# Two query/key projections ahead of the first attention scores in a fused graph-attention and feed-forward kernel

## The edit

Scores now follow their projection by two turns instead of one (LAG 1 to 2), so stage 2 has one turn more. Queries get a third buffer and keys a second one, both in slots of the transposed input (hT) that are read no more. The first mask tile is merged in turn 1; the tables are read back after the slabs of pair 2 instead of pair 1; the gamma fetches are spread anew over the turns (25 as before). Turn 8 takes 5 of the first 6 output slices, and turn 9 takes the sixth.

```diff
-G_STAGE1, G_VALUES, G_PAIRS = (1, 3, 4, 4, 4, 4, 4, 3), (2, 1, 2, 1, 2, 1, 2, 1), (4, 2, 3, 3, 3, 3, 4, 3)
+G_STAGE1, G_VALUES, G_PAIRS = (1, 3, 4, 4, 4, 4, 4, 3), (2, 1, 2, 1, 2, 1, 2, 1), (4, 0, 3, 3, 3, 4, 4, 4)
-LAG = 1
+LAG = 2
 TURNS = PAIRS + LAG + 1
...
+        q2_hi, q2_lo = [*(t[:] for t in q2_hi), hT_hi[:, KO - 2]], [*(t[:] for t in q2_lo), hT_lo[:, KO - 2]]
+        k2_hi, k2_lo = [k2_hi[0][:], hT_hi[:, KO - 1]], [k2_lo[0][:], hT_lo[:, KO - 1]]
+
+        def queries_keys(i):
+
+            return (q2_hi[i % 3], k2_hi[i % 2]), (q2_lo[i % 3], k2_lo[i % 2])
...
-                if i == 1:
+                if i == 2:
 
                     sp.wait_ge(slab_done, STAGE1)
                     for n, till in ((0, 1), (1, NT)):
...
-                    wait(eng, scored, (i - 2 + j) * 6 + 6)
-                    a.activation(qk_hi[i % 2][j][:], bank[BANK_PROJ + j][:, 0:N], ACT.Identity,
+                    wait(eng, scored, (i - 3 + j) * 6 + 6)
+                    a.activation(queries_keys(i)[0][j], bank[BANK_PROJ + j][:, 0:N], ACT.Identity,
...
                 if i == 0:
                     split_pair(0)
+                if i == LAG - 1:
                     make_mask(0)
...
-                if f >= PAIRS - 2:
+                if f >= PAIRS - 1 - LAG:
                     pv_low(f)
...
-                elif i == PAIRS:
+                elif part < (PAIRS - LAG - 1 if i == PAIRS else 1):
 
                     for y in range(2):
-                        out_part(y, (part,))
+                        out_part(y, (part if i == PAIRS else PAIRS - LAG - 1,))
```

More of the change, by code:

```diff
@@ L148, in gnn_ffn_kernel @@
         edges.close()
-        qk_hi = [[sb("q2_hi0", [P, N], F32R, pairs), sb("k2_hi", [P, N], F32R, pairs)]]
-        qk_lo = [[sb("q2_lo0", [P, N], F32R, pairs), sb("k2_lo", [P, N], F32R, pairs)]]
+        q2_hi = [sb(f"q2_hi{u}", [P, N], F32R, pairs) for u in range(2)]
+        q2_lo = [sb(f"q2_lo{u}", [P, N], F32R, pairs) for u in range(2)]
+        k2_hi, k2_lo = [sb("k2_hi", [P, N], F32R, pairs)], [sb("k2_lo", [P, N], F32R, pairs)]
         pv_tail = sb("pv_tail", [P, N], F32, pairs)
@@ L154, in gnn_ffn_kernel @@
         pT_lo = [sb(f"pT_lo{h}", [P, NT, N], F32R, pairs) for h in range(2)]
-        qk_hi.append([sb("q2_hi1", [P, N], F32R, pairs), qk_hi[0][1]])
-        qk_lo.append([sb("q2_lo1", [P, N], F32R, pairs), qk_lo[0][1]])
         pairs.close()
@@ L902, in project_out @@
                 if i < PAIRS:
-                    low_of((qk_lo[i % 2][j][:], qk_hi[i % 2][j][:]), STAGE1 + 2 * i + j + 1, j,
+                    highs, lows = queries_keys(i)
+                    low_of((lows[j], highs[j]), STAGE1 + 2 * i + j + 1, j,
                            bias[:, 3 + j, i:i + 1]).then_inc(proj_lo_made, 1)
@@ L1170, in score @@
                 at = slice(n * P, (n + 1) * P)
-                (q_hi, k_hi), (q_lo, k_lo) = qk_hi[p % 2], qk_lo[p % 2]
+                (q_hi, k_hi), (q_lo, k_lo) = queries_keys(p)
                 for l, r, first, last in ((q_hi, k_hi, True, False), (q_hi, k_lo, False, False),
```

## The program it belongs to

```python
h = layernorm(x)
q, k, v = h @ wq.T + bq, h @ wk.T + bk, h @ wv.T + bv
q2, k2, v2 = q @ wiq.T + biq, k @ wik.T + bik, v @ wiv.T + biv   # 16 heads of 64
mask = full((N, N), -inf).at[src, dst].set(softplus(w)[edge_type - 1])  # 12672 edges, last one wins
attn = softmax(q2 @ k2.T / 8 + mask)
x = x + (attn @ v2) @ wo.T + bo
h = relu(layernorm(x) @ ternary(W1).T + b1)
x = x + h @ ternary(W2).T + b2
```

## Where the time went without the edit

| | before |
|---|---|
| time, median of 3 | 520.69 us |
| profiled execution's own time | 518.37 us |
| its span | 516.6 us |
| PE busy | 470.4 us (91%) |
| DVE busy | 337.3 us (65%) |
| ACT busy | 316.8 us (61%) |
| POOL busy | 200.8 us (39%) |
| mean granted TensorE clock | 0.978 |

### Its profile

The page is one execution under the profiler, slowest core; times in us unless marked ns, Lnnn a source line. Parts: engine busy times, 40 slices in busy tenths (PEclk is TensorE's granted clock), DMA queues, the critical chain, the costliest instruction groups (busy, mean ns, idle before and its releaser), DMA issues.

```text
span 516.6 us, 8148 instructions
## 1 busy us (share of the span) xinstructions
PE 470.4 (91%) x2611; PEld 363.8 (70%) x2611; DVE 337.3 (65%) x792; ACT 316.8 (61%) x547; POOL 200.8 (39%) x171
## 2 busy tenths in 40 slices
PE   0969899999999389999999989979999999999992
PEld 0969899999889368889998768755555555555550
DVE  4849377666654388778787776677575756565642
ACT  7444587776767247777987754155757575656551
POOL 4777767777776227446545630001011000000001
PEclk9979999999999789999999999999999999999997
DMA  7973999999997672554555363006657666656513
GB/s 280 357 279 130 368 399 389 373 320 328 358 349 252 196 285 115 204 180 147 204 201 179 109 245 124 0 20 225 221 189 213 192 207 196 212 193 214 192 41 122
DMA packets 37732, 113.75 MB, mean 220 GB/s; under 512 B 7174, under 2 KB 11340, under 8 KB 37708
## 3 DMA queue, kind: packets, MB, share of 16 engines
q1 hardware_dynamic: 34540, 113.41, 62.9%
q0 software_dynamic: 3168, 0.06, 0.4%
HBM read 108.82 MB, written 4.62 MB: 220 GB/s over the span
## 4 chain that ended last, share of the span: by engine, by line
PE 58%; DMA 17%; issue 7%; DVE 6%; POOL 6%; ACT 3%; SPq 1%; POOLq 0%; ACTq 0%
PE bank L1261 16%; PE bank L1294 16%; DMA mask_table<-value,cell 13%; PE bank L1067 6%; PE bank L1068 5%; PE bank L1069 5%; POOL mask_table L423 5%; PE bank L1204 3%; PE bank L1176 3%; PE bank L1187 3%; DMA stream<-in_ffn_slabs 2%; DMA hT_lo<-mask_table 1%; DMA rows_i<-in_edge_rows 1%; DVE mask_n L848 1%; ACT probs L574 1%
## 5 line engine op out<-in xcount | busy, mean ns | idle before, releaser
L423 POOL DMA_INDIRECT mask_table<-value,cell x99 | 108.8, 1099 | 38.9 <-issue 26.0
L934 DVE SCALAR_TENSOR_TENSOR tern<-stream,thr,sgn 128x1024 f16<-128x1024 f32 x64 | 79.5, 1280 | 20.1 <-PE bank L1294 18.4
L1261 PE MATMUL bank<-h_hi,tern 128*128 128x384 f16 (+2 forms) x272 | 83.6, 317 | 2.6 <-DVE h_lo L1001 2.6
L527 ACT ACTIVATE stream<-stream 128x1024 f32<-128x1024 f32 x64 | 67.5, 1057 | 30.1 <-DMA stream<-in_ffn_slabs 29.9
L1261 PE MATMUL bank<-h_lo,tern 128*128 128x384 f16 (+2 forms) x272 | 83.6, 317 | 0.0
L554 ACT ACTIVATE sgn<-stream,thr 128x1024 f16<-128x1024 f32 x64 | 69.8, 1133 | 2.4 <-DVE thr L924 2.4
L1067 PE MATMUL bank<-hT_hi,w_hi 128*128 128x384 f32 x184 | 62.9, 342 | 6.8 <-DVE w_lo L755 6.8
L1068 PE MATMUL bank<-hT_lo,w_hi 128*128 128x384 f32 x184 | 62.5, 340 | 0.0
L1069 PE MATMUL bank<-hT_hi,w_lo 128*128 128x384 f32 x184 | 62.4, 339 | 0.0
L1294 PE MATMUL bank<-tern,act_hi 128*128 128x512 f16 x192 | 57.3, 379 | 1.1 <-DVE act_lo L1032 1.1
L1294 PE MATMUL bank<-tern,act_lo 128*128 128x512 f16 x192 | 57.3, 379 | 0.0
(11 more groups left out here) (161 smaller groups left out, 969.2 us busy)
## 6 DMA issues: line engine op xcount, KB each, us to landing
stream<-in_ffn_slabs SPq DMA_DIRECT2D x128, 512.0 KB, 4.4
raw<-in_w_slabs SPq DMA_DIRECT2D x56, 512.0 KB, 4.5
probs<-key_scratch SPq DMA_DIRECT2D x11, 576.0 KB, 7.4
mask_table<-zeros SPq DMA_DIRECT2D x4, 576.0 KB, 8.1
mask_table<-value,cell POOLq DMA_INDIRECT x99, 5.5
xs<-in_x SPq DMA_DIRECT2D x3, 512.0 KB, 4.8
out<-xs SPq DMA_DIRECT2D x6, 256.0 KB, 2.2
hT_lo<-mask_table SPq DMA_DIRECT2D x2, 384.0 KB, 5.2
```

What stands on the lines that cost most here:

```text
L423: g.indirect_dma_start(out=tables[t], out_offset=bass.IndirectOffsetOnAxis(ap=cell[:, c:c + 1], axis=0), in_=value[:, c:c + 1], in_offset= ...
L527: a.activation(stream[:, g % 4], stream[:, g % 4], ACT.Abs, accum_out=gacc[:, g:g + 1]).then_inc(gamma_done, 1)
L934: v.scalar_tensor_tensor(out=tern[:, m, u], in0=stream[:, 2 * m + u], scalar=thr[:, m:m + 1], in1=sgn[:, m, u], op0=ALU.is_gt, op1=ALU.min ...
L1261: ins = t_.matmul(bank[BANK_HID + u][:, at], tern[:, 0, u, ko * P:(ko + 1) * P], h[:, ko, at], start=(ko == 0 and part == 0), stop=(ko == ...
```

## Forecast, written ahead of the run

Stage 2 was taken as bound by TensorE once running, its start by the mask. Thin turn 2.8 us, turn 8 perhaps 1 us, less about 0.7 for the later mask: about 3.1 us gained, so 517.6 us, range 513.5 to 520.8.

## On the chip

New time over old: 1.0087, so slower.

The changed kernel takes 524.0 us (median of 6 runs, 522.82 to 525.39) where the kernel before, run beside it, takes 519.96: a ratio of 1.0087, 95% interval 1.0054 to 1.0120. It is slower. The profiled execution took 523.88 us, with a span of 522.1 us against 516.6.

A forecast was written before the change was run, and what follows sets the result against it.

The forecast's parts named there:

- TensorE idles over 8 us before the first scores, and the projection of pair 1 fills it: Start of stage 2: TensorE idles 8.25 us until k_lo of pair 0; pair 1's projections need about that long.
- The first mask tile comes 0 to 1.5 us later, its merge taking what it took: Mask ahead of the first scores: estimated 0 to 1.5 us later; the sum counts about 0.7 us for it.
- The later table read: Table read before the first mask tile: now stands behind another slab, estimated 0 to 1.5 us later.
- Steady turns keep 15.25 us: Steady turns of stage 2: their starts stay 15.25 us apart, so scores run in the old rhythm.
- The extra, thin turn takes 12.5 us instead of 15.25, a gain of 2.8 us: Last turn, without projection or slabs: 12 to 13 us replaces a steady turn of 15.25, gaining 2.8 us.
- Turn 8, lighter for TensorE, gives 1 us back: Turn without projections, 17.84 us before: lighter for TensorE, it may give 1 us back.
- The clock gained in the gap is mostly lost again: Gap before the first scores, granted clock 0.68 before: TensorE reaches full clock there, but that gain is mostly lost again.
- The strongest way to the other side: Reordered slabs and GpSimd's splits delay mask or pair 2 by 4 us, thin turn 15 us: about 524 us; slower 0.10.

## Looking back

### Why the prediction was wrong

The forecast was a gain of some 3 us, to 517.6, with 72 chances in 100 of faster; the kernel went from 519.96 to 524.0 us. The main cause: the time from here on follows the first masked scores, not TensorE's projections, and the change made the first masked score 6.2 us later, while nothing behind it paid back: from there to the feed-forward block both kernels take 156.1 us in the profiled executions, and the extra turn took 15.5 us where 12.5 was forecast. The projections that the change put into TensorE's idle gap weren't on the path. That a late mask alone costs this much is shown in the kernel before; what the changed kernel would take with its whole mask on time was not measured.

- *TensorE idles over 8 us before the first scores, and the projection of pair 1 fills it.* Right. From 169 to 180 us TensorE was busy for 10.78 of 11.00 us after, at a granted clock of 1.00, and for 2.75 before, at 0.70. But the idle time only moved: from 180 to 190 us it was busy for 4.39 us, and its longest wait there was 5.6 us, for the first masked scores.
- *The first mask tile comes 0 to 1.5 us later, its merge taking what it took.* This step failed, twice. Counted from the low half of pair 0's queries, the merge started 3.64 us later, and it took 6.62 us instead of 2.43. The longer merge is contention: its copies have GpSimd's slab splits beside them, which the change drew forward from 185.87 us to 173.69. It is shown from both sides for the length of the merge. In the kernel before, idle repeats of such a split beside the merge made it 7.67 us long and the kernel 0.83% slower (0.52 to 1.15%), as much as the change. In the changed kernel, splits of 32 instead of 1024 columns made it 2.46 us; the kernel then took 523.56 us, 1.0070 to the kernel before (1.0042 to 1.0099), as other waits for the mask and its probabilities took its place. The Trainium skill, on the page "SBUF — State Buffer", section "Who interferes with whom", says that a VectorE instruction with two SBUF inputs contends with a GpSimd instruction that reads SBUF, since its second input comes through an interface that both share. The trace agrees: two copies took 3.38 us beside such work and 1.22 us without.
- *The later table read.* It stands on the sync queue behind the second slab of pair 2, which waits until VectorE has split the second slab of pair 1. So its first transfer was issued at 172.06 us instead of 168.19. In the profiled execution that didn't yet hold up the merge: its chain of waits goes through the last scatter, which was issued 2.2 us later counted from the same point and took 3.97 us to land instead of 2.62, and only then could the last read of the first tile go. But the order would have held the merge up as well: in the run with the splits cut, the last scatter was 2.7 us earlier than in the kernel before, and the merge still started as late as in the change, behind the slabs. With the splits whole and the slabs' bytes cut to an eighth the merge started 0.43 us sooner; with both cut and an early scatter, 1.12 us sooner, still 2.5 us later than before. Taking the old order back made TensorE wait 12.8 us for the slabs of pair 2 and the kernel took 533.3 us. Two paths of about the same length thus end at the merge, and no run took both away. Why the last scatter was later was not isolated either.
- *Steady turns keep 15.25 us.* Right: VectorE's first low halves in two steady turns of the changed kernel start 15.26 us apart.
- *The extra, thin turn takes 12.5 us instead of 15.25, a gain of 2.8 us.* This failed, and it was the term that carried the forecast: it took 15.53 us. The estimate added VectorE's work and a little for the hand-overs. VectorE was busy for 11.92 us of it, TensorE for 11.04, ScalarE for 7.95; none of them bounds it. The chain of waits goes through all three in turn: a score, its masking, its exponential, the low halves, the norms, the transposes. With the output slice taken out of it, it still took 15.33 us. That this chain is about as long as TensorE's work in a steady turn is read from the trace; no run shortened one link of it.
- *Turn 8, lighter for TensorE, gives 1 us back.* It didn't: 17.85 us after, 17.84 before. ScalarE's output slabs stand in it as before; TensorE was busy for 14.32 us of it, so a lighter load on TensorE had nothing to shorten.
- *The clock gained in the gap is mostly lost again.* Right in sign, and too kind. The low clock moved: TensorE had a granted clock of 0.70 and little to do in 169 to 180 us before; after, it had 0.70 in 190 to 200 us, where it was busy for 9.36 of 10 us, and 0.83 in the thin turn. Its busy time grew from 470.4 to 474.1 us. This isn't needed for the slowdown: with the idle splits in the kernel before, TensorE's busy time stayed at 470.7 us, and that kernel was as slow.
- *The strongest way to the other side: the reordered slabs and splits hold up the mask by 4 us and the thin turn lasts 15 us, about 524 us.* This way is the one that was taken, but that its sum met 524.0 is partly luck: the thin turn took 15.5 us, while the first masked score was 6.2 us later and not 4, and the profiled executions are 5.5 us apart where the medians are 4.0. The profile before already had what made it likelier than it was given: the first mask tile as the last thing the scores waited for, and GpSimd idle for 13.7 us around it, so that whatever the change started there would run beside the merge:

```profile
185.87 1.04 POOL L432 CAST w_hi<-raw 128x1024 fp32r<-128x1024 f32 x1 [13.70 <-PE bank L1069]
```

Had the mask not been held up, the change would hardly have paid either; this is argued and not shown. With the slab loads of pair 2 and the splits both cut small, the first masked score was 0.94 us behind the kernel before, and the kernel took 522.46 us, a ratio of 1.0064 (1.0035 to 1.0094) to the kernel before; but its second mask tile was merged 1.5 us later than there. What speaks against a gain is the way behind the mask: from the first values product to the feed-forward block the kernel before took 134.64 us, the changed one 135.50, and the one with loads and splits cut 135.58. The 2.8 us that the thin turn was to save would have to stand there.

### What to carry to other kernels

Idle time of the busiest engine is worth filling only if that work stands between the last releaser and the end; here the gap ended with the mask, and work done in it shortened nothing behind it that the runs could show. Before an engine's work is moved into another's quiet stretch, look at what runs on VectorE and GpSimd there: here two copies on the critical path that take 1.2 us alone took 3.4 beside a split. A turn freed of some engine's work need not be shorter, as the thin turn here wasn't, so follow the chain of waits through one turn, and don't add up busy times.

### What the runs showed of the hardware that was not expected

VectorE's predicated copies between SBUF tensors took about three times as long while GpSimd worked on whole slabs: two copies of 128x384 took 3.38, 3.75 and 3.88 us beside GpSimd's subtract or cast and 1.20 to 1.23 us without. GpSimd lost less: its subtract of 128x1024 took 2.53 instead of 2.40 us, its cast 1.38 instead of 1.04.

It goes the other way too, for scatters. The issue of an indirect transfer on GpSimd takes 0.97 us; issued just after VectorE had started a split (a subtract with both inputs in SBUF), it took 1.91 us. Timelines of VectorE and GpSimd in the changed kernel:

```profile
170.36 1.22 DVE L918 TENSOR_TENSOR w_lo<-raw,w_hi 128x1024 fp32r<-128x1024 f32 x1 [0.33 <-ACT w_hi L575]
```

```profile
170.51 1.91 POOL L430 DMA_INDIRECT mask_table<-value,cell  x1 [0.30 <-issue]
```

The same pair is seen at 170.76 (VectorE) and 170.92 us (GpSimd, 1.92 us) with the slab loads cut, and at 167.40 and 167.53 us (1.94 us) with loads and splits cut. Not every overlap costs as much: in the kernel before, an issue at 168.35 us, 0.80 us after such a split had started, took 1.27 us, and one at 153.83 us, 0.06 us after, took 2.01. The split shown above ran in the kernel before at 179.10 us, after the last scatter; the change drew it forward onto the scatters. No run was made to isolate what that costs.
